# Layer-1 output: scaling by the reciprocal on ScalarE, residual add on GpSimd, in place of both on VectorE

**Trace summary.** How to read it: one execution, slowest core, us unless ns; L and a number is a source line. 1 busy time by engine, 2 the same in 40 slices (tenths; PEclk the granted TensorE clock), 3 DMA queues, 4 the chain that set the end, 5 groups by cost and what they waited for, 6 DMA issues and landing times.

```text
span 1599.3 us, 19924 instructions
## 1 busy us (share of the span) xinstructions
PE 1473.9 (92%) x6685; PEld 1051.3 (66%) x6685; DVE 1244.7 (78%) x1923; ACT 1016.4 (64%) x961; POOL 1.7 (0%) x11
## 2 busy tenths in 40 slices
PE   5999999999999985699999999999999999999998
PEld 3555444444444442578787878787878787778787
DVE  5666455544443669999999999999999999999990
ACT  3333100000010222799999999999999999999984
POOL 0000000000000000000000000000000000000000
PEclk9999999999999998799999999999999999999999
DMA  7998888888899777244444444444444454544410
GB/s 249 309 302 294 310 304 314 304 312 309 315 355 382 268 254 244 86 162 165 165 164 164 164 164 164 166 166 165 173 166 173 166 173 166 171 167 170 166 35 11
DMA packets 113611, 338.07 MB, mean 211 GB/s; under 512 B 8864, under 2 KB 58016, under 8 KB 95136
## 3 DMA queue, kind: packets, MB, share of 16 engines
q1 hardware_dynamic: 81888, 312.36, 56.0%
q10 hardware_dynamic: 31680, 25.17, 4.8%
HBM read 321.77 MB, written 15.73 MB: 211 GB/s over the span
## 4 chain that ended last, share of the span: by engine, by line
PE 39%; ACT 23%; issue 19%; DVE 16%; DMA 2%; ACTq 1%; DVEq 0%
PE psum L697 19%; PE psum L808 11%; ACT mask L531 10%; ACT probT L594 6%; PE psum L799 4%; ACT psum L574 2%; DVE stage L1177 2%; DMA scratch<-in_x_dram 2%; ACT stage L584 1%; DVE moments L853 1%; PE psum L778 1%; DVE scratch L1041 1%; ACT scratch L469 1%; ACT early L584 1%; DVE scratch L998 1%
## 5 line engine op out<-in xcount | busy, mean ns | idle before, releaser
L808 PE MATMUL psum<-probT,feats 128*128 128x256 f32 x2304 | 559.8, 386 | 60.5 <-ACT probT L594 60.1
L697 PE MATMUL psum<-ring_mem,gated 128*128 128x512 f32 x1152 | 511.1, 596 | 0.9 <-DVE gated L988 0.9
L808 PEld LDWEIGHTS psum<-probT,feats 128*128 128x128 f32 x2304 | 414.9, 190 | 133.6 <-ACT probT L594 87.2
L697 PEld LDWEIGHTS psum<-ring_mem,gated 128*128 128x128 f32 x1152 | 217.9, 192 | 249.1 <-issue 245.8
L594 ACT ACTIVATE probT<-psum 128x1024 f32<-128x1024 f32 x288 | 293.2, 1018 | 16.9 <-PE psum L799 16.9
L1186 DVE CUSTOM_DVE_ANT_0 stage<-stage,mask 128x3072 f32<-128x3072 f32 x48 | 161.2, 3359 | 9.1 <-DVE stage L1177 9.1
L799 PE MATMUL psum<-ident,early 128*128 128x128 f32 x1152 | 151.4, 275 | 8.1 <-ACT early L584 8.1
L1186 DVE CUSTOM_DVE_ANT_0 early<-early,mask 128x3072 f32<-128x3072 f32 x44 | 147.8, 3359 | 9.8 <-DVE early L1177 9.8
L799 PEld LDWEIGHTS psum<-ident,early 128*128 128x128 f32 x1152 | 134.6, 141 | 27.7 <-issue 12.0
L799 PE MATMUL psum<-ident,stage 128*128 128x128 f32 x1152 | 149.7, 273 | 1.5 <-ACT stage L584 1.5
L584 ACT ACTIVATE early<-early,negmax 128x3072 f32<-128x3072 f32 x48 | 137.3, 2860 | 15.1 <-DVE negmax L1198 14.7
(11 more groups left out here) (115 smaller groups left out, 1093.2 us busy)
## 6 DMA issues: line engine op xcount, KB each, us to landing
ring_mem<-in_adj_cols_dram SPq DMA_DIRECT2D x144, 1024.0 KB, 5.8
early<-in_adj_dram SPq DMA_DIRECT2D x72, 768.0 KB, 5.6
stage<-in_adj_dram SPq DMA_DIRECT2D x72, 768.0 KB, 5.6
early<-in_adj_dram SPq DMA_DIRECT2D x72, 256.0 KB, 3.1
stage<-in_adj_dram SPq DMA_DIRECT2D x72, 256.0 KB, 3.1
scratch<-carry ACTq DMA_DIRECT2D x12, 768.0 KB, 8.2
carry<-scratch ACTq DMA_DIRECT2D x12, 512.0 KB, 6.9
scratch<-in_x_dram SPq DMA_DIRECT2D x12, 256.0 KB, 8.6
```

The lines of the kernel that those rows point to most:

```text
L697: mm = pe.matmul(acc0[g % 3], gated[:, c * CB + j, :], slot0[:, j, :], start=c == 0 and j == 0, stop=c == NC - 1 and j == CB - 1)
L808: mm = pe.matmul(acc1[qs], feats[:, blk, :], probT[v % 2][:, j * 2 * P:(j + 1) * 2 * P], start=blk == 0, stop=blk == NT - 1)
```

**Starting point.**

- median of 3 runs: 1599.49 us (1598.91 to 1600.77)
- profiled execution, its own time: 1601.04 us
- span of the profiled execution: 1599.3 us
- PE busy: 1473.9 us (92%)
- PE weight load busy: 1051.3 us (66%)
- DVE (VectorE) busy: 1244.7 us (78%)
- ACT (ScalarE) busy: 1016.4 us (64%)
- POOL (GpSimd) busy: 1.7 us (0%)
- chain that ended last: PE 39%, ACT 23%, issue 19%, DVE 16%, DMA 2%

**Reference program.**

```python
def gnn0(x, adj, ...):                      # layer 0, residual inside
    x_norm = layernorm(x) * g_in + b_in
    gate = hard gumbel choice from x_norm @ Wn + bn + noise
    view2 = (adj * gate[:, None] * gate[None, :]) @ x_norm
    fg = sigmoid(concat([x_norm, view2]) @ Wg + bg)
    fused = fg * (x_norm @ W1 + b1) + (1 - fg) * (view2 @ W2 + b2)
    return layernorm(fused + x) * g_out + b_out

def gnn1(X, A, W, b, a_s, a_r):             # layer 1, dense attention under a mask
    H = X @ W.T + b
    e = leaky_relu(A * (H @ a_s) + A * (H @ a_r).T, 0.2)
    return softmax(where(A > 0, e, -9e15), axis=1) @ H

h = relu(layernorm(x));  x = x + gnn0(h, adj, ...)
h = relu(layernorm(x));  x = x + gnn1(h, adj, ...)
```

**Change tried.** VectorE keeps the sum of the row sums and its reciprocal, and does them at the start of an even step instead of between its scores and its row maximum. ScalarE copies the turned sums from PSUM to the output buffer, one 128 x 128 tile at a time with the reciprocal as per-partition scale, a quarter of a pair after the copy of the sums. GpSimd adds the residual in place; the store waits for GpSimd.

```diff
--- before.py
+++ after.py
@@ -295,7 +295,8 @@
         probs_turned = sem("probs_turned")
         probT_ready = [sem("probT_ready0"), sem("probT_ready1")]
         probs_summed = sem("probs_summed")
-        fin_vec = Steps(sem("fin_vec"), ["total", "rinv", "scaled", "out"])
+        fin_vec = Steps(sem("fin_vec"), ["total", "rinv"])
+        fin_scaled, fin_out = sem("fin_scaled"), sem("fin_out")
         fin_turned = sem("fin_turned")
         xm_loaded = sem("xm_loaded")
         out_stored = sem("out_stored")
@@ -381,7 +382,7 @@
                 sp.dma_start(x1_in, by_tile(x_mid)[:, bass.ts(q, 2), :]).then_inc(xm_loaded, 16)
 
             def store_out(q):
-                sp.wait_ge(fin_vec.sem, fin_vec.at(q, "out"))
+                sp.wait_ge(fin_out, q + 1)
                 sp.dma_start(by_tile(out)[:, bass.ts(q, 2), :], fin).then_inc(out_stored, 16)
 
             def next_pair(i, q, first=False):
@@ -419,6 +420,11 @@
                 for part in range(2):
                     row = 64 * c + 32 * part
                     pool.memset(pick[row:row + 1, c, :], 1.0).then_inc(ident_ready, 1)
+
+            for q in range(NQ):
+                pool.wait_ge(fin_scaled, q + 1)
+                pool.wait_ge(xm_loaded, 16 * (q + 1))
+                pool.tensor_tensor(fin, fin, x1_in, ALU.add).then_inc(fin_out, 1)
 
 
         @block.scalar
@@ -599,6 +605,15 @@
                     act.wait_ge(fin_turned, q)
                 act.activation(oT, acc1[qs], ACT.Copy).then_inc(sums_copied, 1)
 
+            def scale_out(q, qs):
+                act.wait_ge(fin_turned, q + 1)
+                act.wait_ge(fin_vec.sem, fin_vec.at(q, "rinv"))
+                if not (isinstance(q, int) and q == 0):
+                    act.wait_ge(out_stored, 16 * q)
+                for t in range(2):
+                    mm = act.activation(fin[:, t, :], final[qs][:, t * P:(t + 1) * P], ACT.Copy, scale=rinv[:, t:t + 1])
+                mm.then_inc(fin_scaled, 1)
+
             def step(i, s, start=False, fresh=False, last=False, here=True):
 
 
@@ -618,6 +633,9 @@
                     if base == 0 and not start:
                         j, t = at_slot(i, s - 4)
                         copy_sums(2 * j + t // 2, t // 2)
+                    if base == VU // 4 and not start:
+                        j, t = at_slot(i, s - 4)
+                        scale_out(2 * j + t // 2, t // 2)
 
 
             last = NG - 1
@@ -643,6 +661,7 @@
             for v in range(VU // 2 - 1, VU):
                 evacuate1(NI - 1, 2, v, False)
             copy_sums(NQ - 1, 1)
+            scale_out(NQ - 1, 1)
 
 
         @block.tensor
@@ -1201,25 +1220,19 @@
 
                 fv = fin_vec
                 vec.wait_ge(exp_done, 4 * (q + 1))
+                if not (isinstance(q, int) and q == 0):
+                    vec.wait_ge(fin_scaled, q)
                 vec.tensor_reduce(rinv[:], sums[:, 2 * qs:2 * qs + 2, :], AX.X, ALU.add).then_inc(fv.sem, 1)
                 vec.wait_ge(fv.sem, fv.at(q, "total"))
                 vec.reciprocal(rinv[:], rinv[:]).then_inc(fv.sem, 1)
-                vec.wait_ge(fv.sem, fv.at(q, "rinv"))
-                vec.wait_ge(fin_turned, q + 1)
-                vec.wait_ge(xm_loaded, 16 * (q + 1))
-                if not (isinstance(q, int) and q == 0):
-                    vec.wait_ge(out_stored, 16 * q)
-                vec.tensor_tensor(fin, tiles(final[qs], 2), per_tile(rinv[:], P), ALU.mult).then_inc(fv.sem, 1)
-                vec.wait_ge(fv.sem, fv.at(q, "scaled"))
-                vec.tensor_tensor(fin, fin, x1_in, ALU.add).then_inc(fv.sem, 1)
 
             def step(i, s, first):
 
                 q = 2 * i + s // 2 - 2
+                if s % 2 == 0 and not first:
+                    finish(q, s // 2)
                 score(i, s, 0)
                 score(i, s, 1)
-                if s % 2 == 0 and not first:
-                    finish(q, s // 2)
                 row_max(i, s)
```

**Estimate beforehand.** The prediction took ScalarE to be nearly as much a limit as VectorE in the attention pairs. From 1599.5 us it took 6 us for 22 pairs and added 0.7 for the tail: about 1594.5 us, range 1587 to 1600.

**After the run.** The kernel now needs 0.72% less time.

The changed kernel took 1587.99 us (median of 9 runs, 1582.95 to 1593.84); the kernel before took 1599.49 us (9 runs, 1598.89 to 1600.86). The ratio is 0.9928, with a 95% interval of 0.9911 to 0.9946: 11.5 us faster, on the interval 8.6 to 14.2 us. In two later series the kernel before took 1595.6 us (25 runs) and 1594.73 us (7 runs), up to 4.8 us less than in this one; the changed kernel was not run in them, so the 11.5 us carry that drift.

A forecast was written before the change was run, and what follows sets the result against it.

The forecast's parts named there:

- Only its wait for VectorE, 0.67 us a pair, can be given back: Attention pairs: ScalarE, nearly as much a limit as VectorE, can regain only its 0.67 us wait for negmax.
- 1.01 us a pair as taken off it: VectorE's finishing, from the reciprocal's end to the row maximum: 1.01 us a pair, 22 us if VectorE alone set the pace.
- The wait for the load is fixed and stays: ScalarE's masks in each pair: their adjacency-load wait, 0.69 us, is timed against ScalarE's own work and remains.
- Two small copies, 0.40 us a pair: ScalarE's two added 128x128 copies in each pair: 0.15 to 0.25 us each, 0.4 us a pair.
- The sum a pair: Net gain in each attention pair: 0.67 - 0.40 = 0.27 us, over 22 pairs 6 us.
- The tail costs 0.7 us more: After the last turn: two ScalarE copies and a GpSimd add replace two VectorE operations, one more hand-over, 0.7 us more.
- The other side: Each pair: ScalarE copies cost 0.76 us against 0.67 saved; with longer tail about 1603 us; slower by over 0.2%: 0.09.

**Why the prediction was right, and which of its terms were off.**

The forecast was 1594.5 us, a gain of 5 us, in a range of 1587 to 1600; 1587.99 us was measured, inside it by 1 us, with a gain of 11.5 us. The direction and the mechanism held; the forecast gain was under half of what came. (Its own terms, 1599.5 - 6 + 0.7, make 1594.2 us.) That the total fell inside owes something to the width of the range and to where the first part of the kernel happened to lie in each series; the comparison that is free of this is the next one.

**The main cause.** VectorE set the length of a pair before, and the change takes two of its operations out of each. The pair then shortens until ScalarE's own chain, its work and its waits for the adjacency loads, sets it. With one disturbing load cut short in both kernels, the kernel before took 1590.91 us and the changed one 1579.73 us, 11.2 us less; a pair fell from 39.45 to 38.97 us. That VectorE was the limit before is shown by its waits, which in 704.5 us name no other engine, and by moving its finishing behind the row maximum with nothing taken away: ScalarE's waits moved, a pair stayed at 39.47 us. That ScalarE is the limit after is shown from both sides: its scaled copies made twice lengthened a pair by 0.35 to 0.49 us, and one more VectorE operation of 128x256 in each pair, 0.14 us of VectorE's chain, changed nothing (1579.65 us). TensorE, busy for 73.0 of 78.3 us in the kernel before, has the same work in all of these kernels, and no lengthening of ScalarE's distances ahead of its copies of TensorE's blocks is over 0.04 us a pair, so it is not the limit in either.

**"Only its wait for VectorE, 0.67 us a pair, can be given back": right in kind, too small.** The view of waits counts idle time from the end of the last record. An unhindered ScalarE instruction starts ahead of that end: in the kernel before, the next one followed 0.90 us after the start of a copy that is recorded with 1.02 us. So each stop behind such a copy costs about 0.12 us more than its idle time, and stops shorter than that do not appear as idle at all. By the distances between starts, 0.99 us a pair was lost to VectorE in the profiled kernel before, and 1.19 us with the load cut. This is the term that was most off. ScalarE gave back all of it. VectorE did not become the limit again: the prediction read 1.01 us a pair as taken off it, and by the distances between its starts, waits for TensorE left out, its pair went from 39.43 to 38.50 us, 0.93 us. So with the load cut VectorE has about 0.45 us to spare in a pair of 38.97.

**"The wait for the load is fixed and stays": it stays, but it is not fixed.** It grew from 0.61 to 0.85 us a pair in the two kernels with the cut, and took back 0.24 us. The reading that fits is that part of the load's time had passed in the stops for VectorE: with the finishing behind the row maximum, ScalarE waited 28.5 us for VectorE in 18 pairs and had no wait for a load left in the view.

**"Two small copies, 0.40 us a pair": 0.50 us.** Each is recorded with 0.39 us and takes 0.25 us from start to start. The Trainium skill ("ScalarE: Activation LUTs", What ACT_TABLE_LOAD costs) gives an ACTIVATE 186 ns plus 0.833 ns a column and 93 ns for each operand that is a column of values; by that page I estimate 386 ns for 128 columns with such a scale. The trace agrees: 394 ns is the median of 48. The page has neighbours overlap by 93 ns; for these copies out of PSUM it is about 140 ns here.

**The sum a pair.** 1.19 - 0.50 - 0.24 = 0.45 us, and 0.48 was measured, where the prediction had 0.67 - 0.40 = 0.27. Over all 21 steady intervals between copies of sums, where the prediction counted 22 pairs, the mean is 0.49 us, together 10.3 us.

**A term that was missing.** In the last scored pair no masks and relus are left for ScalarE, and with the load cut it waited 1.75 us for VectorE's last row maximum before and 0.32 us after. This interval fell from 37.10 to 35.39 us, 1.7 us, three and a half times what a steady one gave.

**"The tail costs 0.7 us more": 0.85 us.** From the last copy of sums to the end it is 4.09 us before and 4.94 us after. Together 0.1 (an earlier start) + 10.3 + 1.7 - 0.85 = 11.2 us, all of the difference of the two spans with the cut (1589.1 and 1577.9 us).

**The other side did not come.** The prediction's strongest case for a slower kernel was a full 0.38 us for each small copy, 0.76 us a pair; from start to start each took 0.25 us.

**What looked like part of it and was not.** The first two profiles differ by 18.2 us, and 10.1 of them lie in the first part, where a load of x landed at another time. With that load cut to 8 partitions the attention part starts at 639.42 and 639.33 us in the two kernels. In uncut executions this part floats: where the load took 32.2, 31.8 and 30.3 us to land the attention part began at 648.0 to 649.4 us, one of the three a form of the changed kernel, and where it took 25.5 us at 639.4. In a later series the kernel before itself ran from 1592.54 to 1601.56 us. Why it was steady within 2 us in the first nine runs is open. Open too is why the wait for loads was 0.98 us a pair in the changed kernel's profile and 0.85 us with the cut; this makes its attention part 3 us longer than the one with the cut.

**What to carry to other kernels.**

Where two engines are both near full, work taken off the first is worth only the distance to the second, and work laid on the second is paid from that distance. Here ScalarE had 1.19 us of waits for VectorE to give back in a pair; it paid 0.50 us of new copies and 0.24 us of longer waits for loads from them, and 0.48 us was left, while about 0.45 us of what VectorE had been freed of lay idle. Read that distance from the distances between starts, not from the idle column, which here showed 0.67 of 0.99 us. And compare where the touched stage begins in both profiles before any time is laid to a change: 10 us of the first difference had come from a load in another stage.

**What the runs showed of the hardware.**

A ScalarE copy of 128 columns from PSUM with a per-partition scale is recorded with 0.39 us and repeats every 0.25 us. The GpSimd add of 128x256 took 0.72 to 0.74 us where it ran clear of VectorE's operation on two tensors in SBUF, and VectorE's add of this size 0.42 us. The Trainium skill ("GPSIMD Engine Reference", Elementwise — side-by-side cycle accounting) has this add 1.96 times slower than VectorE's on 2048 columns; at 256 columns the rows here make it 1.7 times.

In the steady stretch GpSimd's add did not run clear. Three times in the changed kernel, each with VectorE's operation beside it:

```profile
700.36 2.35 DVE L1184 SCALAR_TENSOR_TENSOR early<-r_row,s_col,early 128x2048 f32<-128x2048 f32 x1
701.12 2.18 POOL L427 TENSOR_TENSOR scratch<-scratch 128x256 f32<-128x256 f32 x1 [698.37 <-ACT scratch L614]
...
1130.20 2.35 DVE L1184 SCALAR_TENSOR_TENSOR stage<-r_row,s_col,stage 128x2048 f32<-128x2048 f32 x1
1132.35 0.79 POOL L427 TENSOR_TENSOR scratch<-scratch 128x256 f32<-128x256 f32 x1 [38.10 <-ACT scratch L614]
...
1169.55 2.35 DVE L1184 SCALAR_TENSOR_TENSOR early<-r_row,s_col,early 128x2048 f32<-128x2048 f32 x1
1171.46 1.04 POOL L427 TENSOR_TENSOR scratch<-scratch 128x256 f32<-128x256 f32 x1 [38.31 <-ACT scratch L614]
1171.82 1.28 DVE L1193 SCALAR_TENSOR_TENSOR early<-psum,s_col,early 128x1024 f32<-128x1024 f32 x1
```

The first add looks like a slow first one, but it is not: VectorE's operation ended at 702.71, 1132.55 and 1171.90 us, and the adds at 703.30, 1133.14 and 1172.50, 0.59 to 0.60 us behind it each time. All 22 adds of the changed kernel that began while VectorE's operation ran ended 0.59 to 0.60 us behind its end, whether they are recorded with 0.78 or 2.18 us; the last two, with no such operation beside them, took 0.73 and 0.72 us. So what these records have over 0.73 us is time in which GpSimd was held up by VectorE. The following VectorE operation, which reads PSUM and one tensor in SBUF, ran beside the adds and held nothing up. VectorE lost nothing to the adds: its operation on two tensors in SBUF lay between 2.347 and 2.355 us in the attention part of the changed kernel, and between 2.345 and 2.355 us in the kernel before, which has no such adds. The Trainium skill ("GPSIMD Engine Reference", Specifications) names contention between GpSimd and VectorE instructions with two SBUF inputs; these rows agree, and GpSimd alone paid. It paid from 38 us of idle time a pair, so it cost the kernel nothing.

With the DMA engines full, one load of 256 KB in rows of 512 bytes, behind one of 768 KB on ScalarE's queue and issued within 0.5 us of the same time, took 32.2 us to land in one execution and 25.5 us in another. "DMA: Bandwidth & Descriptors" of the Trainium skill (Queues, rings and completion order) says that each DMA engine takes turns between its queues packet by packet; no run here tells whether that order made the 7 us.
